# A decoder layer on eight cores: in the first blocks of attention the probabilities become the stationary operand

### What does this kernel compute?

```python
scores = jnp.einsum('bhqd,bhkd->bhqk', q, k) / jnp.sqrt(jnp.float32(HEAD_DIM))
scores = jnp.where(causal[None, None], scores, -jnp.inf)      # self attention only
attn = jax.nn.softmax(scores, axis=-1)
out = jnp.einsum('bhqk,bhkd->bhqd', attn, v)
out = out.transpose(0, 2, 1, 3).reshape(b, t, D_MODEL)
...
x = x + _L0_attn_ref(_layernorm(x, axis=-1), ...)
x = x + _L0_xattn_ref(_layernorm(x, axis=-1), ctx_1024, ctx_1024, ...)
x = x + _L0_ffn_ref(_layernorm(x, axis=-1), ...)
```

### Which lines change?

In the blocks of `PROMPT`, the probabilities of a head (128 keys x 128 queries) are the stationary operand, and its 17 columns of values and ones stream. The result stands in the output bank as queries x features at once, in the layout that `divide` reads, and TensorE raises the semaphore `out_steps` to the count that `out_turn` would have reached. `out_copy` and `out_turn` are left out there, with their letters in the two tables of order. Waits on `valued` count only the other blocks (`phased`). All other blocks are as before.

```diff
-    return steps + [(z, kind, s) for kind in ("values", "out_copy", "out_turn", "divide", "feature_turn", "feature_hi",
-                                              "feature_lo", "project", "residual")]
+    turned = () if prompt else ("out_copy", "out_turn")
+    return steps + [(z, kind, s) for kind in ("values", *turned, "divide", "feature_turn", "feature_hi", "feature_lo",
+                                              "project", "residual")]
...
+        def values_taken(engine, z, s, b):
+
+            if b in PROMPT[z]:
+                engine.wait_ge(out_steps[z][s].sem, out_steps[z][s].at(b, OUT_TURNED))
+            else:
+                engine.wait_ge(valued[z][s].sem, valued[z][s].at(phased(z, b)))
...
-                        act.wait_ge(valued[before][s].sem, valued[before][s].at(its_block))
+                        values_taken(act, before, s, its_block)
...
+                    if b in PROMPT[z]:
+
+                        for head in range(HEADS):
+                            last = mm(out_bank[s][:, VW * head:VW * head + HD + 1], probs[s][:, head, :],
+                                      values[z][b % 2][:, s, head, 0:HD + 1], start=True, stop=True,
+                                      skip_group_check=True)
+                        last.then_inc(out_steps[z][s].sem, OUT_TURNED)
+                        continue
                     for head in range(HEADS):
                         g, k = divmod(head, HG)
                         last = mm(out_bank[s][VW * k:VW * (k + 1), g * SEQ:(g + 1) * SEQ],
```

More of the change, by code:

```diff
@@ L244 @@
     SCALAR: (
[L245 to L249, removed]
+        "WWIWWZIIWKWIIKIWIWUVIVKUVUVUIKWWIVIUIIUWUVXKVIWXIUIUVVWUABAIBIVABWABTSWSIITABXTSXSTFTKFFSFFKDFTTTCTI"
+        "SDTSFDSFDSTIDTSCITFSTDCFCITCSTICSFFXTDTSXCFSKTSTTFKICTSDSFSFSDDCFDSFFCDCITSITCSCFTDFTICSIXDFFTSXTTSF"
+        "TFKSTFTCISDFSDSFTDSFIDKSDFTFCTSFCITCCTSFCFITISDXTFSCXFTDSTKTSFFTIFKDCSTSISDSDFDSDCFFITSCFTFCTDCFSTCI"
+        "IFXFTSTSCFXFTSFTDFSTFKTCSFSTSSFDFTCSFCTFSFCCSTKCTSXTFFSDXSDCFDFDDTSTFFDTTFCKSSSTSFSCDFFCTDSCFFCDFCXD"
+        "XCFFDFFDFDCFCFCDCCDDCDDFDCFFDFFGGFGFGFGGFFGGFFGGFGGG"),
     VECTOR: (
@@ L256 @@
     TENSOR: (
[L257 to L264, removed]
+        "MMMMMMMIMIIIIIKMIKIVIUVVUUIVUVUIVUVUIVUKVUVIKIUVIVUUVVIUUIUXUIVXVUUVIVUIUAVABAIUBBVAABIAABUVBBVABIBT"
+        "SAISBATXABSTXFSTKFFTFFDFSKCFFDFDCFDFCDFTFTCFTFCTFSIDTSIDTSFDSFITDFCSTITSDSTIFCFTDFCIFSCTFFSTCFFCTXSD"
+        "FFTXSCFFTKSCFFDSTCDKCTCDFCTIDFFCTSDFSDTFSFSDIDSCDFFFICFSDCFSDITFCSITCFFFCSTFIDCTFFFDFXSFFFTXFFFTFSTF"
+        "FTSKSTDCCDKDFCFDFCFDTCITCSDFSISFFDFTDFSFDICSDTFSFFTFCSIFTFCFSFTICFFFTSCITDCFXFDSCTFXFTFDSFKSTCFDTFSF"
+        "DFFCFKCTDCITDFFDCIDFCFSTSSDTSIDFCDSFFDISFFFSCDTFCFFTSFICFTCFSIDTFCXFFFCTFFSFFTFXSTFDFFSTFFFFFCSTDCDK"
+        "DFCFFCFTCKCTSDFSTDSFFSDFFFCSTTCFSFFSFCTFCSFFSTCFFTXFSTCFXDSFFDFCDFSCFDFFSDTFFTCDFCFDFCTKTCDDFCFSFFST"
+        "SDSTDCFSDTFFDFSFCFSDCKFCSTDFFFCDXFFCXFFCFFCFDFFFFCFFCDFCDFCFDCFFFDDDCFDCDFCDFFCDDCDDCFDCFFFFDFDCDFFF"
+        "FFFGFGGGGGFFFFGGGFFFFGGFGGGFGFGGFFFGFGGGFGGGGGGGGFFFFGGGG"),
 }
@@ L883, in _ @@
                         for s in range(NSEQ):
-                            act.wait_ge(valued[SELF_OUT][s].sem, valued[SELF_OUT][s].at(b - 2))
+                            values_taken(act, SELF_OUT, s, b - 2)
                     h = b % 2
@@ L953, in _ @@
                 if kind == "out_copy":
-                    act.wait_ge(valued[z][n].sem, valued[z][n].at(b))
+                    act.wait_ge(valued[z][n].sem, valued[z][n].at(phased(z, b)))
                     nc.scalar.copy(outT[n][:, :], out_bank[n][:, :]).then_inc(out_steps[z][n].sem, 1)
@@ L1159, in _ @@
                         for s in range(NSEQ):
-                            dve.wait_ge(valued[CROSS_OUT][s].sem, valued[CROSS_OUT][s].at(b - 2))
+                            values_taken(dve, CROSS_OUT, s, b - 2)
                     h = b % 2
```

### What does the profiler show before the change?

One profiled execution on the slowest core, in us unless ns is written; L12 is line 12 of the kernel. 1 busy time (PEld: TensorE's weight loads), 2 busy tenths in 40 slices (PEclk: granted clock), 3 DMA queues, 4 the chain that ended last, 5 costly groups with the idle time before them and its releaser, 6 DMA issues.

```text
span 439.3 us, 12187 instructions; the slowest of 8 cores (433.5 to 439.3 us)
## 1 busy us (share of the span) xinstructions
PE 399.7 (91%) x4854; PEld 342.2 (78%) x4854; DVE 338.1 (77%) x831; ACT 240.6 (55%) x489; POOL 218.6 (50%) x234
## 2 busy tenths in 40 slices
PE   5378878988999999999999989899999999988996
PEld 5258767766788878998889878788888788867885
DVE  4558799999778998879889888479875966676432
ACT  3435646864597457662776377444775554442331
POOL 6628567330577526644456444464157215402574
PEclk9788989999999999999999999999999999999999
DMA  7555344613422123221431123222510041002201
GB/s 191 140 156 153 91 143 131 172 46 86 151 65 66 44 57 132 63 64 46 114 121 45 42 62 107 53 77 84 148 36 14 28 129 41 1 26 98 98 1 48
DMA packets 43592, 37.03 MB, mean 84 GB/s; under 512 B 5392, under 2 KB 40592, under 8 KB 42512
## 3 DMA queue, kind: packets, MB, share of 16 engines
q1 hardware_dynamic: 43536, 36.26, 29.2%
HBM read 21.38 MB, written 2.16 MB: 54 GB/s over the span
## 4 chain that ended last, share of the span: by engine, by line
PE 56%; DVE 22%; DMA 7%; issue 5%; POOL 4%; ACT 3%; SPq 2%; POOLq 0%; DVEq 0%; ACTq 0%
PE gate_up_bank L1262 15%; PE down_bank L1262 9%; PE score_bank L1439 9%; PE setup_bank L1262 7%; PE out_bank L1467 5%; PE out_bank L1262 3%; DMA x_halves<-in_wide 2%; DVE top_prompt L1177 2%; DVE top_score L1177 2%; PE out_bank L1475 2%; DVE rotary_parts L1101 2%; DMA coef_rows<-coef_scratch_ffn 2%; SPq L673 2%; DVE wide_lo L993 1%; POOL hidden L827 1%
## 5 line engine op out<-in xcount | busy, mean ns | idle before, releaser
L1177 DVE TENSOR_REDUCE top_score<-score_bank 128x4 f32<-128x512 f32 x102 | 68.6, 684 | 17.3 <-PE score_bank L1439 16.4
L950 ACT ACTIVATE probs<-score_bank 128x512 f32<-128x512 f32 x102 | 60.1, 597 | 32.4 <-PE score_bank L1439 30.4
L1262 PE MATMUL gate_up_bank<-xT_hi_ffn,wide_hi 128*128 128x256 f16 x280 | 76.4, 273 | 0.4 <-DVE gated L1232 0.4
L1262 PE MATMUL gate_up_bank<-xT_hi_ffn,wide_lo 128*128 128x256 f16 x280 | 76.3, 272 | 0.0
L1262 PE MATMUL gate_up_bank<-xT_lo_ffn,wide_hi 128*128 128x256 f16 x280 | 76.2, 272 | 0.0
L833 POOL TENSOR_TENSOR hidden_lo<-hidden,hidden_hi 128x512 f16<-128x512 f32 x35 | 40.6, 1160 | 64.9 <-ACT hidden_hi L986 64.8
L827 POOL TENSOR_TENSOR hidden<-hidden,coef_rows 128x512 f32<-128x512 f32 x28 | 35.8, 1277 | 45.9 <-DVE hidden L1239 35.9
L800 POOL TENSOR_SCALAR_AFFINE_SELECT probs<-probs 128x512 f32<-128x512 f32 x64 | 42.0, 666 | 26.2 <-ACT probs L950 25.9
L811 POOL TENSOR_TENSOR rotary_parts<-rotary_parts 128x512 f32<-128x512 f32 x16 | 20.3, 1269 | 30.1 <-DVE rotary_parts L1101 30.1
L956 ACT COPY outT<-out_bank 128x512 f32<-128x512 f32 x32 | 18.7, 584 | 27.7 <-PE out_bank L1467 27.4
L931 ACT CAST score_bank<-causal_bf 128x512 f32<-128x512 bf16 x48 | 28.1, 590 | 8.7 <-DVE top_score L1177 8.5
(11 more groups left out here) (285 smaller groups left out, 1193.5 us busy)
## 6 DMA issues: line engine op xcount, KB each, us to landing
coef_rows<-coef_scratch_ffn SPq DMA_DIRECT2D x7, 1024.0 KB, 5.9
x_in<-in_x SPq DMA_DIRECT2D x8, 256.0 KB, 3.4
ctxT_in<-in_ctxT SPq DMA_DIRECT2D x16, 128.0 KB, 3.1
x_again<-in_x SPq DMA_DIRECT2D x8, 256.0 KB, 3.0
q_packed_selfo<-self_qk_hi SPq DMA_DIRECT2D x64, 32.0 KB
k_packed_selfo<-self_qk_hi SPq DMA_DIRECT2D x32, 64.0 KB, 2.4
k_packed_crosso<-cross_qk_hi SPq DMA_DIRECT2D x32, 64.0 KB, 2.9
q_packed_crosso<-cross_qk_hi SPq DMA_DIRECT2D x32, 64.0 KB, 2.4
```

The lines of the kernel that those rows point to most:

```text
L950: nc.scalar.activation(probs[s][:, g * HG:(g + 1) * HG, :], bank[:, :].rearrange("p (h q) -> p h q", h=HG), ACT.Exp, scale=SCORE_SCALE).th ...
L1177: nc.vector.reduce_max((top_prompt if b in PROMPT[z] else top_score)[s][:, heads:heads + HG], bank[:, :].rearrange("p (h k) -> p h k", h=H ...
L1262: last = mm(dst, a, b, start=(n == 1 and not opened), stop=(closes and n == 3 * len(pairs)), skip_group_check=True)
```

### How fast was the old version?

| | before |
|---|---|
| time, median of 3 runs | 440.71 us (440.47 to 440.95) |
| span of the profiled execution, slowest core | 439.3 us |
| PE busy (TensorE matmul) | 399.7 us, 91% |
| PEld busy (TensorE weight load) | 342.2 us, 78% |
| DVE busy (VectorE) | 338.1 us, 77% |
| ACT busy (ScalarE) | 240.6 us, 55% |
| POOL busy (GpSimd) | 218.6 us, 50% |
| chain that ended last | PE 56%, DVE 22%, DMA 7%, issue 5% |

### What was expected?

VectorE was taken to bound the changed stage from about 46 to 93 us, TensorE the time after 96 us. The shorter chain's gain and longer TensorE blocks nearly cancel, 0.2 us longer: 440.9 us, range 438.7 to 444.5.

### What happened to the run time?

Change in run time: +5.9%.

| | before | after |
|---|---|---|
| time, median of 6 runs | 440.89 us (440.47 to 441.49) | 466.91 us (466.06 to 469.81, and one at 500.01) |
| ratio of the times | | 1.0588 (95% interval 1.0554 to 1.0621) |
| span of the profiled execution, slowest core | 439.3 us | 465.6 us |
| PE busy | 399.7 us | 427.0 us |
| PEld busy | 342.2 us | 370.6 us |

The forecast was 440.9 us with a range of 438.7 to 444.5. The time went into the stretch that the change touches. Lines moved: the probabilities' product of the first blocks is now line 1476, the exponentials 958, the two remaining transposes 1498.

A forecast was written before the change was run, and what follows sets the result against it.

The forecast's parts named there:

- the length of a pass: Values steps on TensorE: each of 32 passes paced by 0.056 us of unhidden float32 load, so 1.8 us a step.
- the 1.2 us of old work: TensorE work replaced per step: values 0.81 us plus transposes 0.39 us, without the pipeline's tail of 0.27 us.
- the 5.7 us idle from 52 to 96 us: TensorE's idle time in the changed stage, set against 3.6 us of added work, about 0.6 us each time.
- The strongest way to the other side: Values steps: unhidden loads, 0.13 us a pass, 4.1 us a step, VectorE starved, about 447 us; slower by over 0.2%: 0.40.
- no gain and 0.2 us lost: Whole kernel: the shorter chain's gain and the longer TensorE blocks' cost about cancel, leaving 0.2 us longer.
- VectorE sets the pace before the change: From about 46 to 93 us VectorE was taken as the limit, busy 42.7 of the 44 us after 52 us.
- ScalarE's freed 3.5 us: Six dropped output copies of 0.586 us each free ScalarE, which was said not to set the pace.
- the shorter chain: Values to division: without copy and transposes the division can begin some 0.4 us earlier.

### Why was the prediction wrong?

**The main cause.** After the change a values step, the product of the probabilities and the values of one sequence, consists of 32 passes, each of which loads 128 float32 columns and streams 17, and a pass lasts as long as its load: at the full clock of 2.4 GHz a pass starts every 0.11 us. Reading the same operands as 16-bit numbers, in the same order and with as many passes and columns, brought a pass to 0.025 us and the kernel to 445.2 us (442.8 for the kernel before beside it), so the loss went from 5.9% to 0.5%. Streaming 128 columns instead of 17 over the same float32 loads left a step at 3.7 us, so it is the load and not the stream. In the old form 32 passes took 1.08 us; a pass loaded only 32 columns and four heads shared the array, and four of its passes took 0.11 us together (with its products issued four times, 32 such groups took 3.70 us). So a step went from 1.08 to at least 3.7 us on TensorE, six times. The Trainium skill has the same price for the load ("TensorE: Matmul & The Clock Gate", section "LDWEIGHTS (loading the stationary operand)": the columns divided by 1.2 give the nanoseconds). An estimate from it is 107 ns for 128 columns; the trace agrees at the full clock with its 0.11 us, and at the half clock the measured 0.21 us decides.

**The second cause, not forecast at all.** With so little streamed per load, TensorE's clock fell to half, 1.2 GHz: from 80 to 100 us the eight cores had 0.57 to 0.74 granted, where the kernel before had 1.00. It did so although TensorE was busy 19.75 of those 20 us on the slowest core. A step then took 6.96 us, and the scores between the steps took 0.43 us a group instead of 0.22. With 128 columns streamed over the same loads the clock stayed at 1.00 and the kernel took 452.1 us, 2.2% more than before; with 17 columns it was 5.9%. So of the loss of 26 us some 10 belong to the load's pace at the full clock (net of what copy and turns save) and some 16 to the clock. With the 16-bit reads and 17 columns it fell too, though less, to 0.79 to 0.83 from 80 to 100 us, and there, with short steps, the loss was 0.5% in all.

**The step that failed: the length of a pass.** The forecast took the load from a transpose, as 329 - 273 = 56 ns "that nothing hides", and got 1.8 us a step; measured were 0.11 us a pass and 3.7 us a step at the full clock, 0.21 and 7.0 us at the half. The error lies in the reading: the excess of one matmul's recorded duration over the median is not the time that a load holds up the next. The transposes themselves were a good witness by the distance of their starts: two of 0.27 us took 0.38 us together, so 0.11 us each. With 0.11 us the same sum gives 32 x 0.11 = 3.5 us, about 2.3 us more on TensorE per step after the 1.2 us of old work is taken off, and 14 us in all against the 5.7 us idle from 52 to 96 us, which is a slower kernel. The sum also had no term for the clock.

**The strongest way to the other side was nearly right.** It had a load of 0.13 us that nothing hides, steps of 4.1 us and about 447 us. The size of the pass was close (0.11 us at the full clock) and VectorE did starve (busy 10.67 of 20 us from 80 to 100 us, instead of 19.68), but the price was too low. With the clock kept, steps of 3.7 us gave 452.1 us without copy and turns and 455.8 us with them; with the clock that fell it was 466.9. Too much idle time of TensorE was counted as usable: in the old form with its products issued four times, the steps added 6 x 2.6 = 15.7 us and 13.1 us of them came out in the time.

**What was right.** For steps of the length that it assumed, the forecast had no gain and 0.2 us lost: VectorE sets the pace before the change, and ScalarE's freed 3.5 us and the shorter chain bring nothing that shows. With 16-bit reads, 128 columns streamed and steps of 1.86 us, so without either cost, the kernel took 443.0 us against 442.1 (ratio 1.0033, 1.0005 to 1.0060) with VectorE busy 19.49 of 20 us from 80 to 100 us. When TensorE sets the pace, copies and turns are worth 3.7 us, the difference between the two kernels with steps of 3.7 us; their orders differ too, so this is not their price alone.

**What stays open.** The split between load and clock comes from a kernel that also streams more, and from runs of two sittings: the clock's part is 14.8 us by the medians (466.9 and 452.1) and 16 us by the ratios, so it is right to a microsecond or two. Whether the third of a per cent lost with 16-bit reads and 128 columns streamed comes from the steps or from an order laid out for other lengths was not tried. Nor was it separated whether a group of four passes in the old form takes its 0.11 us for 4 x 32 columns loaded or for the 128 float32 columns streamed.

### What carries over to other kernels?

Before exchanging the operands of a matmul, count the columns loaded beside the columns streamed, with the load's rate for that type, and take that rate from the distance between starts, not from recorded durations; a float32 product whose load is wide and whose stream is narrow goes at the load's pace. Then ask what the array will stream: a TensorE that is busy only with loads can lose half its clock, and all its other work in that stage pays too. Taking away a copy that is not on the engine that sets the pace was no gain here, and idle time of the engine that gets the new work is not usable where its results are awaited.

### What was not expected of the hardware?

- The clock can fall with TensorE busy throughout: with 17 float32 columns streamed per load of 128 it was busy 8.00 of 8.00 us from 44 to 52 us, and the granted clock went from 1.00 in the first half to 0.58 in the second; from 88 to 92 us it was 0.50. With up to 128 columns streamed over the same loads a pass still took 0.11 us and the clock stayed at 1.00.
- The same 128 columns hold up the next pass for 0.11 us as float32 at the full clock and for no more than 0.025 us as bfloat16, although that read only the upper half of every four bytes. The Trainium skill ("TensorE: Matmul & The Clock Gate", section "Weight-path perf modes — Fast Weight Load (FWL) and DoubleRow") has a faster load for 128 columns of a type other than float32, strided too, and the trace agrees.
- A load of 128 x 128 float32 is recorded with 140 ns ahead of a transpose and 192 ns ahead of a product, and yet both kinds start 0.11 us apart.
